# Which engine copies the attention outputs of the late queries out of PSUM, in a vision transformer layer with routed experts

**Profiler page.** One profiled execution on the slowest core, in us unless ns is written; L12 is line 12 of the kernel. 1 busy time (PEld: TensorE's weight loads), 2 busy tenths in 40 slices (PEclk: granted clock), 3 DMA queues, 4 the chain that ended last, 5 costly groups with the idle time before them and its releaser, 6 DMA issues. The chain is left out here.

```text
span 4272.6 us, 125211 instructions
## 1 busy us (share of the span) xinstructions
PE 3771.8 (88%) x46314; PEld 2927.1 (69%) x46314; DVE 3212.4 (75%) x8302; ACT 2734.5 (64%) x8257; POOL 1100.4 (26%) x1976
## 2 busy tenths in 40 slices
PE   3889898888898988998888998988989888878998
PEld 2677776666777777667666777777777666665776
DVE  4787777777777778777777777877777777775665
ACT  2677666666666767666666666767766666653443
POOL 0222222222222222222222222222222222221222
PEclk7999999999999999999999999999999999998999
DMA  5122222211222222222221122222222222116664
GB/s 189 47 57 57 57 55 53 55 47 41 51 51 52 54 55 57 57 57 55 53 51 45 44 51 52 53 53 57 57 57 55 55 53 49 40 44 210 209 213 153
DMA packets 251462, 298.89 MB, mean 70 GB/s; under 512 B 57273, under 2 KB 234019, under 8 KB 241362
## 3 DMA queue, kind: packets, MB, share of 16 engines
q1 hardware_dynamic: 232114, 262.59, 23.1%
q0 software_dynamic: 18912, 29.35, 2.0%
HBM read 123.50 MB, written 39.28 MB: 38 GB/s over the span
## 5 line engine op out<-in xcount | busy, mean ns | idle before, releaser
L973 ACT ACTIVATE p_s<-bank,smin 128x128 f32<-128x128 f32 (+1 forms) x4864 | 1442.2, 365 | 663.8 <-DVE smin L1098 648.1
L1098 DVE TENSOR_REDUCE smin<-bank 128x3 f32<-128x384 f32 (+1 forms) x1792 | 903.5, 504 | 501.5 <-PE bank L778 482.3
L793 PE MATMUL bank<-ident_s,p_s 128*128 128x128 f32 (+1 forms) x4864 | 830.3, 274 | 244.4 <-DVE pt_f L1104 135.1
L793 PEld LDWEIGHTS bank<-ident_s,p_s 128*128 128x128 f32 (+1 forms) x4864 | 534.6, 139 | 383.6 <-issue 314.0
L1017 POOL TENSOR_TENSOR w_s<-o_raw 128x192 f32<-128x192 f32 (+1 forms) x512 | 308.0, 602 | 1492.5 <-DVE o_raw L1062 1492.1
L763 PE MATMUL bank<-masks_s,mask_id_s 128*128 128x384 f16 (+1 forms) x1792 | 551.2, 308 | 76.1 <-PEq L1160 62.0
L1104 DVE TENSOR_TENSOR pt_f<-bank,pt_f 128x384 f16<-128x384 f32 x1024 | 559.0, 546 | 1.0
L965 ACT CAST pt_f<-bank 128x384 f16<-128x384 f32 x1024 | 504.6, 493 | 0.0
L850 PE MATMUL bank<-wgu_s,w_s 128*128 128x384 f16 (+1 forms) x2304 | 410.9, 326 | 0.0
L254 PE MATMUL bank<-zt,wqkv_s 128*128 128x394 f16 x1980 | 370.4, 331 | 6.2 <-DVE zt L364 1.2
L778 PE MATMUL bank<-stacks_f 128*128 128x128 f16 (+1 forms) x2048 | 339.3, 247 | 0.0
(11 more groups left out here) (134 smaller groups left out, 6518.2 us busy)
## 6 DMA issues: line engine op xcount, KB each, us to landing
stacks_f<-qt_f SPq DMA_DIRECT2D x771, 73.9 KB, 2.1
stacks_f<-kt_f SPq DMA_DIRECT2D x1542, 36.9 KB, 2.1
wx_t<-wx_d SPq DMA_DIRECT2D x36, 1344.0 KB
x_raw<-x_t_dram SPq DMA_DIRECT2D x34, 1182.0 KB, 6.5
rec_t<-rec_d SPq DMA_DIRECT2D x36, 582.0 KB, 3.9
v_f<-v_f SPq DMA_DIRECT2D x64, 194.9 KB
stacks_f<-w_dram SPq DMA_DIRECT2D x2, 1536.0 KB
wx_d<-w_s SPq DMA_DIRECT2D x8, 384.0 KB
```

The lines of the kernel that those rows point to most:

```text
L793: mm = nc.tensor.transpose(turned[0:kn, j * rows:j * rows + rows], p_slot(u)[:, j * kn:j * kn + kn], ident_s[0:rows, 0:rows])
L973: ins = nc.scalar.activation(p_slot(s)[:, j * kn:j * kn + kn], bank[s % SR][0:rows, j * kn:j * kn + kn], ACT.Exp, scale=-1.0, bias=smin[0: ...
L1098: nc.vector.tensor_reduce(least, ps, AX_X, ALU.min).then_inc(S["min_ready"], 1)
```

**Starting point.**

| what | before |
|---|---|
| time, median of 3 | 4273.38 us |
| the profiled execution's own time / its span | 4274.41 us / 4272.6 us |
| TensorE matmul busy | 3771.8 us (88%) |
| VectorE busy | 3212.4 us (75%) |
| ScalarE busy | 2734.5 us (64%) |
| GpSimd busy | 1100.4 us (26%) |
| the copies of line 1062 | 512, mean 557 ns, 285.0 us busy |
| granted TensorE clock, mean | 0.979 of full speed |

**Task.**

```python
h = concat(cls_tok, patches @ W_proj.T + b_proj)           # 64 x 197 x 192
def attn(x):                                                # x = layernorm(h)
    for e in range(4):                                      # 4 sets of 12 heads of 16 each
        q, k, v = x @ wq[e].T, x @ wk[e].T, x @ wv[e].T
        s = q @ k.T / sqrt(16)
        s = where(0 <= i - j < 64, s, -1e30)                # sliding window of 64 keys
        outs += [(softmax(s) @ v) @ wo[e].T]
    fused = concat(outs)
    return silu(fused @ w_gate.T) * (fused @ w_up.T)
h = h + attn(layernorm(h))
h = h + routed_ffn(layernorm(h))                            # each token goes to one of 4 experts
```

**Patch.** The copy of window w out of bank 6 stays on VectorE for even w (early queries) and goes to ScalarE for odd w (late queries). On VectorE it stood at the end of a step's minimum and subtraction. On ScalarE it stands at the head of the same step, ahead of the cast and the exponentials. The last window's copy, after the loop over steps, moves to ScalarE as well. The waits and the signals are the same.

```diff
+                    def take_late(w):
+                        act.wait_ge(S["pv_mm"], window_end(w))
+                        if w >= 2:
+                            act.wait_ge(S["o_ready"], w - 1)
+                        nc.scalar.copy(o_raw[0:LATE, w % 2], o_bank(LATE)).then_inc(S["o_copied"], 1)
+
                     for s in range(UNITS + LAG_HI):
+                        w = window_at(s, LAG_OC)
+                        if w is not None and w % 2:
+                            take_late(w)
                         u = s - LAG_HI
                         if 0 <= u < UNITS:
                             act.wait_ge(S["pt_mm"], u + 1)
...
+                    take_late(2 * G - 1)
                     for g in range(G - 3, G):
                         act.wait_ge(S[f"stacked{g % 3}"], stacks_done(g))
                     project_hi(act, NV)
...
                         w = window_at(s, LAG_OC)
-                        if w is not None:
+                        if w is not None and w % 2 == 0:
                             take_o(w)
...
-                    take_o(2 * G - 1)
                     invert_o(2 * G - 1)
                     project_lo(dve, NV)
```

**Predicted.** It took TensorE as nearly always busy in the main loop, stopped mainly by VectorE; at most 2.45 us an iteration, taken as 1.3, x 32 = 42 us, gave 4231 us, between 4195 and 4268.

**Effect.** The edit hardly moved the run time (-0.38%).

The changed kernel takes 4258.43 us (median of 7 runs, 4254.58 to 4261.14); measured anew beside it, the kernel before takes 4273.86 us (7 runs). The ratio is 0.9962, 95% interval [0.9951, 0.9973]: 15.4 us less, where 42 us were forecast. The profiled execution took 4254.58 us, its span is 4252.8 us.

What follows compares the result with a forecast made beforehand.

Steps and rivals of the forecast that it cites:

- The direction: Whole kernel: faster by over 0.2% at chance 0.78, within 0.2% at 0.12, slower by over 0.2% at 0.10.
- the window that the forecast was read from: Main loop, one late window: without VectorE's copy the next minimum starts 0.35 us earlier, shrinking TensorE's later 0.79 us wait.
- ScalarE's cast and exponentials: Behind ScalarE's copy in the loop: cast about 0.5 us later, exponentials about 0.15 us late after 0.33 us of idle time.
- The tail: After the loop over steps: the eighth copy gains nothing, since both engines only wait for TensorE there.
- the gain of a typical window: Seven loop windows: at most 0.35 us each, 2.45 us an iteration; TensorE limits about half, so 1.3 us taken.
- the pool from which the gain was drawn: Main loop: TensorE's transposes wait for VectorE's low-half subtraction, 13.2 us in two iterations, 6.6 us an iteration.
- The opposite way: Seven loop windows: ScalarE delays casts and exponentials, transposes wait 0.3 us more than saved, 67 us, 4340 us; slower's chance 0.10.

**Why the gain came, and why it was 15 us and not 42.**

The copies moved off VectorE were worth 28.5 us and not 42, since three of the seven windows gave nothing and the others less than the one that the forecast was read from. Of that, 12 us were given back, since more iterations ran for a while with TensorE's clock at its half level.

**What was right.** The direction, and the mechanism in the window that the forecast was read from. There VectorE's copy stood between TensorE's scores and the next minimum, and its removal brought the group's last transpose forward by 0.30 us (0.35 us had been read). ScalarE's cast and exponentials cost nothing: the cast was held up by 0.37 us (0.5 forecast) and the exponentials by 0.01 us (0.15 forecast), and with ScalarE's copy cut from 0.48 to 0.15 us the steps behind it came no earlier at any window. The tail gave nothing of its own that the runs show; with two windows alone moved and the tail's copy left on VectorE, the end won the same 0.39 us. The time also lies inside the stated range of 4195 to 4268 us, but that is luck: nothing in the forecast stood for the half-clock time that took 12 us back.

**The step that failed first: the gain of a typical window.** The forecast took 0.35 us from one window, counted about half of seven, and came to 1.3 us an iteration. The example was one of the two best. By step the seven in the loop gave 0.11, 0, 0, 0, 0.30, 0.11 and 0.40 us, together 0.92 us: three windows gave nothing, about as many as assumed, but the other four gave 0.23 us on average and not 0.35. With only the second to fourth moved, no step of the iteration moved (115.06 us against 115.05); with only the fifth and seventh moved, the iteration was 0.69 us shorter. How far the copy held back the next minimum could be read at each window before the change: 0.21, 0.04, 0.19, 0.19, 0.35, 0.69 and 0.69 us behind its scores. At the second window the scores came only as the copy ended (2001.89 us, and the minimum started at 2001.93), and in the changed kernel VectorE stands still before that minimum:

```profile
1646.54 0.23 DVE L1108 TENSOR_REDUCE smin<-bank 65x1 f32<-65x68 f32 x1 [0.49 <-PE bank L768]
```

Its 0.49 us are about the whole copy. At the third window the minimum did come earlier (0.04 us behind its scores and not 0.19), but VectorE stood still before the following one already before the change, and now does so for longer; before and after:

```profile
2013.74 0.56 DVE L1098 TENSOR_REDUCE smin<-bank 128x3 f32<-128x384 f32 x1 [0.48 <-PE bank L778]
```

```profile
1658.34 0.56 DVE L1108 TENSOR_REDUCE smin<-bank 128x3 f32<-128x384 f32 x1 [0.63 <-PE bank L778]
```

The fourth is alike, with 0.11 and 0.27 us two minima further on. TensorE sets the pace there, and VectorE's gain became idle time. Nor was the pool from which the gain was drawn, 6.6 us an iteration of transposes that wait for VectorE, evidence of its size: it is 13.2 us in 230 us before and 13.5 after.

**The step that was missing: half-clock time.** The forecast's sum has no term for TensorE's clock, and that is the second half of the miss. 0.92 us x 31 (the iterations between the first and the last start) is 28.5 us, and 16.8 us of it were left in the profiled loop. An iteration ends with ten dummy products, matmuls whose result nobody reads; then TensorE stands still for 2 us at the barrier between iterations, and in some iterations, here called long, its clock is at half level for 3.4 us behind it (granted clock 0.53 to 0.55 in the stretch), which costs 1.67 us. A loss of clock came in 18 of 31 iterations before and in 23 after, in two of these later in the iteration and twice as dear. How many there are goes with the iteration's length. Where a long iteration followed another, their half-clock stretches lay 116.05 us apart, and the closer a long iteration came to that, the more of them there were (one execution each):

| kernel | long iteration, us | from 116.05 | iterations with a loss, of 31 |
|---|---|---|---|
| all copies on ScalarE, 4 dummy products | 114.7 | -1.35 | 7 |
| all copies on ScalarE, 7 dummy products | 114.75 | -1.3 | 8 |
| all copies on ScalarE | 115.2 | -0.85 | 16 |
| changed, 7 dummy products | 115.3 | -0.75 | 18 |
| changed | 115.80 | -0.25 | 23 |
| changed, ScalarE copies one element but in the second window | 115.82 | -0.23 | 24 |
| two late windows on ScalarE | 116.03 | -0.02 | 31 |
| changed, 12 dummy products | 116.12 | +0.07 | 26 |
| changed, ScalarE copies one element | 116.24 | +0.19 | 24 |
| changed, 15 dummy products | 116.6 | +0.55 | 21 |
| three late windows on ScalarE | 116.74 | +0.69 | 18 |
| before | 116.74 | +0.69 | 18 |

With the copies as in the changed kernel, the number of dummy products does not order this table (7, 10, 12 and 15 give 18, 23, 26 and 21), and neither does the copy; the distance does. The mean granted clock of all executions goes the same way, from 0.983 in the first row over 0.979 (changed, 7 dummy products) and 0.975 (changed) down to 0.974 (two late windows) and up to 0.979 (before). One kernel does not fit in: with ScalarE's copy behind its exponentials the first five iterations, 116.15 to 116.24 us long, had no stretch at all, and later ones of 119.4 us had two each, at a distance of 119.46 us from those of the next. So 116.05 us is not the only distance at which they follow each other. Why it is 116.05 us, and why nearness to it matters, is not shown here.

**The sum as it was.** In the profiled pair: 28.5 us won by copies that no longer stood in VectorE's way, 12 us given back by half-clock time, 3 us won outside these iterations: 19.5 us by this sum, and 19.8 us between the two spans. The medians differ by 15.4 us. Executions of the changed kernel scatter by 6.6 us, four times the 1.67 us of a stretch, and those of before by 2.3; the profiled one is the fastest of seven. The two slowest have a mean granted clock of 0.974 and the two fastest of 0.976, which fits more stretches in the slower ones, but only one execution has a profile.

**The opposite way did not come**, with ScalarE holding up casts and exponentials until the transposes wait (4340 us). A slower kernel came only by another way: with ScalarE's copy behind its exponentials the bank comes free too late, TensorE's products wait for the copy (33.2 us in all), and the kernel takes 4349.8 us.

**What to carry to other kernels.**

A gain read from one place of a software pipeline is that place's gain; read each one, and ask of each whether the relieved engine soon stands still anyway, waiting for the one that sets the pace, since there the gain turns into idle time. Where a loop stops TensorE once a turn, count its turns by length before adding up a gain: a kernel can be made 0.7 us faster in every turn and have all of it taken back by more turns at half clock, and half a microsecond less of dummy work gave 12 us on top of its own 15. And work that is moved well can be moved further: all copies on ScalarE and six dummy products fewer made 4193.6 us of 4258.4.

**What the runs showed of the hardware.**

- A stop of TensorE of 2 us at a loop's barrier was followed in some iterations by 3.4 us at half clock, and in others by none. How many hung on tenths of a microsecond of the iteration's length: 31 of 31 at 116.03 us, 26 at 116.12, 18 at 116.74, 8 at 114.75. Half-clock stretches of iterations in a row lay 116.05 us apart, and 119.46 us in a kernel whose iterations took 119.4 us.
- A quicker copy on ScalarE made the kernel slower. GpSimd's add then started beside a VectorE instruction with two inputs in SBUF, which took 0.67 us and not 0.23, and TensorE waited: 14 us over the kernel (4272.7 against 4258.8 us).
- Moving the copies of two or three windows alone lengthened the experts' part behind the loop from 451 to 458 and 461 us. There ScalarE waited 4.3 and 4.6 us for nothing that the profile shows; before the change such a wait of 3.4 us was hidden, and in the changed kernel there was none. What moves this stop stays open.
